# Attention denominators through memory, their product on GpSimd, and the second pair of maxima behind the values

## The chip, the cores and the metric

The kernel runs on one core of one Trainium2 chip. Its time is the device time of one execution in microseconds. Before the change three runs took 3303.7, 3310.28 and 3316.37 us, a median of 3310.28.

## The reference

Four layers work on 3327 tokens of 256 features, each behind a layer norm and added to its input: a graph layer over a dense adjacency matrix, a mixture of 8 experts, a second graph layer, and an attention layer followed by a second mixture. Only the attention is touched here:

```python
scores = jnp.einsum('bqhd,bkhd->bhqk', q, k) / np.sqrt(dk).astype(np.float32)
attn = jax.nn.softmax(scores, axis=-1)
ctx = jnp.einsum('bhqk,bkhd->bqhd', attn, v).reshape(B, S, D)
x = x + ctx @ wo + bo
```

There are 8 heads of 32 features. Every token attends to every token.

## The kernel before

The tokens are padded to 26 tiles of 128. In `attend` (from L1001) a block is a group of 4 heads (two groups) and 256 queries (13 chunks), so 26 blocks. A block has 13 cycles (c = 0 to 12), and a cycle handles two tiles of 128 keys.

In each cycle TensorE computes the scores of two key tiles, transposed, as keys by queries (L1109): a tile has two units of two heads, and there are three PSUM banks for units. ScalarE takes the exponential of each unit (L1215) into a ring of six tiles of probabilities. TensorE multiplies the values of the tiles of the cycle before by their probabilities (L1126, `values`). The denominators of 10 of the 26 tiles are added on TensorE by products with ones (L1115, `shares`); the other 16 are added up by GpSimd (POOL, L1091 and L1095), and their sum goes through TensorE once a block (`close`, in c = 0 of the next block).

The exponential needs a maximum to subtract. The maxima of a later block are computed ahead: TensorE multiplies queries by keys (L1147, and L1153 for the last 256 keys), two matmuls of 32 partitions to a job, and VectorE reduces the result over the keys (L1244, L1247). A cycle has two such jobs, for heads 0 and 1 and for heads 2 and 3. Jobs use the two halves of a PSUM tensor in turn, and a job waits until the job two before it has been reduced (`x_free`). The maxima become a row of the stacked queries by a small product in c = 10 (`row`, L1170) and two copies on ScalarE (L1227).

In c = 0 of the next block, when the accumulators are complete, ScalarE copies sums of values and denominators to SBUF (`oz`, L1233). Denominators stand there as [128, 256]: each head's row of 256 is repeated over its 32 partitions. In c = 1 to 4 VectorE inverts 64 columns of them (L1265) and multiplies (L1267) into `cx`. In c = 6 TensorE multiplies `cx` by the output weights (L1158), as one more job in the same PSUM tensor, and VectorE adds the result to x (L1253).

The order on each engine is written out by hand, in loops over the cycles; semaphores join the engines. `attention_jobs` (L965) lists the jobs of each cycle; maxima start 17 cycles before their block. On TensorE a cycle runs: three score units, both maxima jobs, the fourth score unit, the values, the output job, the row. SP (the queue of loads) waits for the last maxima of a block before it loads queries (L1050), and for the last scores of a block before it loads stacked queries (L1057).

Of the kernel before, what the change touches and what calls it, by code (L numbers as in the profile page):

```python
# [16 lines left out]
P = 128  # L17
# [940 lines left out]
POOL_ADDS = len(POOL_TILES) - 1  # L958
CYCLES = NT // 2
BLOCKS = HG * NCH  # L960
MAX_AHEAD, ROW_AT, DIVIDE_AT, DIVIDE_PARTS, OUT_AT = 17, 10, 1, 4, 6
K_PIECES = [(0, 7), (7, 14), (14, 20), (20, NT)]


# [36 lines left out]
def attend(nc, m, t, s):  # L1001


    jobs = attention_jobs()
    flat = [job for cycle in sorted(jobs) for job in jobs[cycle]]
    last_max = {job[2]: job[0] for job in flat if job[1] == "tail"}
    tile_unit, row_unit = score_units()
    S_BANKS = 3
# [5 lines left out]
    scored, taken, used = s("scored"), s("scores_taken"), s("probs_used")  # L1014
    x_made, x_free, max_made = s("x_made"), s("x_free"), s("max_made")
    pool_added, summed, evacuated, context = s("pool_added"), s("summed"), s("evacuated"), s("context")
    with ExitStack() as ctx:
        def sb(name, shape, dt=F32):
            return ctx.enter_context(nc.sbuf_tensor(named("at_" + name), shape, dt))
# [7 lines left out]
        pool_sum = sb("pool_sum", [P, 2, FOUR, CHUNK])  # L1027
        part_max, maxima = sb("part_max", [P, 2, FOUR, QT, NP // KEYS + 1]), sb("maxima", [P, FOUR * QT], BF16)
        oz, rden, cx = sb("oz", [P, 2, CHUNK]), sb("rden", [P, CHUNK]), sb("cx", [P, CHUNK])

        ps_s, ps_oz = pb("s", [P, S_BANKS, 2, CHUNK]), pb("oz", [P, 2, CHUNK])
        ps_x = pb("x", [P, 4, KEYS])
# [2 lines left out]
        @block.sync  # L1035
        def _(sp):
            def load_stack(hg, piece):
                cols = slice(K_PIECES[piece][0] * P, K_PIECES[piece][1] * P)
                for r, part in enumerate((0, 0, 1)):
                    sp.dma_start(kst[r * DK:(r + 1) * DK, :, cols].bitcast(F32),  # L1040
                                 m.qk[part, HG + hg, :, cols].rearrange("(h p) n -> p h n", p=DK)).then_inc(k_loaded[piece], 16)

            def load_keys(hg):
                sp.dma_start(keys[:, hg, :].bitcast(F32), m.qk[0, HG + hg]).then_inc(keys_loaded[hg], 16)

            def load_queries(g):
                hg, b = divmod(g, NCH)
                if g >= 2:
                    sp.wait_ge(x_made, last_max[g - 2] + 1)
                sp.dma_start(queries[:, g % 2, :].bitcast(F32), m.qk[0, hg, :, b * CHUNK:(b + 1) * CHUNK]).then_inc(queries_loaded[g % 2], 16)  # L1050

            def load_query_stack(g):
                hg, b = divmod(g, NCH)
                if g >= 2:
                    sp.wait_ge(scored, tile_unit[(g - 1) * NT - 1] + 2)
                for r, part in enumerate((0, 1, 0)):
                    sp.dma_start(qst[r * DK:(r + 1) * DK, g % 2, :, :].bitcast(F32),  # L1057
                                 m.qk[part, hg, :, b * CHUNK:(b + 1) * CHUNK].rearrange("(h p) n -> p h n", p=DK)).then_inc(q_loaded[g % 2], 16)

            load_queries(0)  # L1060
            load_keys(0)
            load_queries(1)
            load_query_stack(0)
            for piece in range(len(K_PIECES)):
                load_stack(0, piece)
            load_query_stack(1)
            sp.dma_start(wo[:], t["wo"]).then_inc(wo_loaded, 16)
            load_keys(1)
            load_queries(2)
            for g in range(2, BLOCKS):  # L1070
                if g + 1 < BLOCKS and g != NCH + 1:
                    load_queries(g + 1)
                load_query_stack(g)
                if g == NCH:
                    for piece, (_, end) in enumerate(K_PIECES):
                        if piece == 2:
                            load_queries(g + 2)
                        sp.wait_ge(scored, tile_unit[(NCH - 1) * NT + end - 1] + 2)
                        load_stack(1, piece)

        @block.gpsimd
        def _(pool):
            pool.memset(kst[STACK:STACK + 1].bitcast(F32), 1.0).then_inc(ones_row, 1)
            for g in range(BLOCKS):
                for n, k in enumerate(POOL_TILES[1:], 1):
                    tile = g * NT + k
                    pool.wait_ge(taken, tile_unit[tile] + 2)
                    if n == 1:
                        if g >= 2:
                            pool.wait_ge(summed, g - 1)  # L1090
                        pool.tensor_tensor(pool_sum[:, g % 2], probs[:, (g * NT + POOL_TILES[0]) % RING], probs[:, tile % RING],  # L1091
                                           ALU.add).then_inc(pool_added, 1)
                    else:
                        pool.wait_ge(pool_added, g * POOL_ADDS + n - 1)
                        pool.tensor_tensor(pool_sum[:, g % 2], pool_sum[:, g % 2], probs[:, tile % RING], ALU.add).then_inc(pool_added, 1)  # L1095

        @block.tensor
        def _(pe):
# [37 lines left out]
            def run(job):  # L1136
                u, kind, g, qt, hp, kc = job
                pair = u % 2 * 2
                if u >= 2:
                    pe.wait_ge(x_free, u - 1)  # L1140
                if kind == "max":
                    if qt == hp == kc == 0:
                        pe.wait_ge(queries_loaded[g % 2], g // 2 * 16 + 16)
                        pe.wait_ge(keys_loaded[g // NCH], 16)
                    for hh in range(2):
                        at = slice((2 * hp + hh) * DK, (2 * hp + hh + 1) * DK)
                        last = pe.matmul(ps_x[:, pair + hh, :], queries[at, g % 2, qt * P:(qt + 1) * P],  # L1147
                                         keys[at, g // NCH, kc * KEYS:(kc + 1) * KEYS], start=True, stop=True)
                elif kind == "tail":
                    for q in range(QT):  # L1150
                        for hh in range(2):
                            at = slice((2 * hp + hh) * DK, (2 * hp + hh + 1) * DK)
                            last = pe.matmul(ps_x[:, pair + hh, q * CHUNK:q * CHUNK + NP - kc * KEYS], queries[at, g % 2, q * P:(q + 1) * P],  # L1153
                                             keys[at, g // NCH, kc * KEYS:NP], start=True, stop=True)
                else:
                    pe.wait_ge(context, 2 * DIVIDE_PARTS * (g + 1))
                    for q in range(QT):
                        last = pe.matmul(ps_x[:, pair + q, 0:D], cx[:, q * P:(q + 1) * P], wo[:, g // NCH, :], start=True, stop=True)  # L1158
                last.then_inc(x_made, 1)
# [16 lines left out]
            for cycle in sorted(jobs):  # L1176
                g, c = divmod(cycle, CYCLES)
                if 0 <= g < BLOCKS:
# [2 lines left out]
                        pe.wait_ge(taken, row_unit[g] + 2)  # L1181
                    scores(g, 2 * c, (0, 1))
                    scores(g, 2 * c + 1, (0,))
                for job in jobs[cycle]:
                    if job[1] != "out":
                        run(job)
                if 0 <= g < BLOCKS:
                    scores(g, 2 * c + 1, (1,))
                if g >= 0 and c:
# [3 lines left out]
                elif g >= 1:  # L1193
                    values(g - 1, NT - 2)
                    values(g - 1, NT - 1)
                    close(g - 1)
                for job in jobs[cycle]:
                    if job[1] == "out":
                        run(job)
                if c == ROW_AT and 0 <= g + 1 < BLOCKS:  # L1200
                    row(g + 1)

# [1 line left out]
        def _(act):  # L1204
# [13 lines left out]
            for cycle in sorted(jobs):  # L1218
# [10 lines left out]
                if g >= 1 and c == 0:  # L1229
                    act.wait_ge(summed, g)  # L1230
                    if g >= 2:
                        act.wait_ge(context, 2 * DIVIDE_PARTS * (g - 1))
                    act.activation(oz[:], ps_oz[:], ACT.Copy).then_inc(evacuated, 1)  # L1233

        @block.vector
        def _(dve):
# [18 lines left out]
            for cycle in sorted(jobs):  # L1255
                g, c = divmod(cycle, CYCLES)
                for job in jobs[cycle]:
                    take(job)
                if g >= 1 and DIVIDE_AT <= c < DIVIDE_AT + DIVIDE_PARTS:
                    done = 2 * (DIVIDE_PARTS * (g - 1) + c - DIVIDE_AT)  # L1260
                    at = slice((c - DIVIDE_AT) * CHUNK // DIVIDE_PARTS, (c - DIVIDE_AT + 1) * CHUNK // DIVIDE_PARTS)
                    dve.wait_ge(evacuated, g)
                    if done:
                        dve.wait_ge(context, done)
                    dve.reciprocal(rden[:, at], oz[:, 1, at]).then_inc(context, 1)  # L1265
                    dve.wait_ge(context, done + 1)
                    dve.tensor_tensor(cx[:, at], oz[:, 0, at], rden[:, at], ALU.mult).then_inc(context, 1)  # L1267
            dve.wait_ge(x_free, len(flat))


# [34 lines left out]
class Memory:  # L1305


    def __init__(self, nc, ctx):
# [22 lines left out]
        self.slots1 = dram("slots1", [MOE1_CHUNKS * CHUNK + NP, D])  # L1331
        self.results0, self.results1 = dram("results0", [MOE0_CHUNKS * CHUNK, D]), dram("results1", [MOE1_CHUNKS * CHUNK, D])
        self.x_kept, self.qk = dram("x_kept", [P, NT * D]), dram("qk_parts", [2, 2 * HG, P, NP])


def program(nc, t, out, phases="gnn0 moe0 gnn1 att moe1"):
# [93 lines left out]
```

## Time and profile before

| | |
|---|---|
| median of 3 runs | 3310.28 us |
| the profiled execution's own time | 3309.5 us |
| its span | 3307.9 us |
| TensorE matmuls busy | 2545.2 us (77%) |
| VectorE busy | 2123.7 us (64%) |
| ScalarE busy | 1521.4 us (46%) |
| GpSimd busy | 1176.1 us (36%) |
| mean granted TensorE clock | 0.886 of full speed |

The span is one execution from the first to the last instruction. The attention stage with its lead-in takes roughly 1540 to 2823 us of it, and its 26 blocks start near 1576. PE is TensorE's matmuls, PEld its weight loads, DVE VectorE, ACT ScalarE, POOL GpSimd, SPq the queue that issues loads. "x6" is a number of merged instructions, and a bracket tells the idle time of the engine before an instruction and what ended it. Ends of matmuls are modelled, so starts are the safer numbers.

### The profile page before, as it was taken

How to read it: one execution, taken by the hardware profiler on the slowest of the kernel's cores; microseconds unless marked ns; L12 is line 12 of the kernel's file. 1: busy time of each engine (PE TensorE's matmuls, PEld its weight loads, DVE VectorE, ACT ScalarE, POOL GpSimd, SP SyncE). 2: the span in 40 equal slices, each digit the busy share in tenths (PEclk: the TensorE clock that was granted, in tenths of full speed). 3: DMA queues.
4: the chain of work that ended last, by engine and by line, in shares of the span. 5: the costliest groups of instructions: out<-in, count | busy, mean ns of one | idle time of the engine just before them, and what ended most of it. 6: DMA issues, size and time to landing. Idle time of an engine off the chain costs nothing. (4 is left out here: it accounts for less than half of the span.)

```text
span 3307.9 us, 54374 instructions
## 1 busy us (share of the span) xinstructions
PE 2545.2 (77%) x20856; PEld 1940.7 (59%) x20856; DVE 2123.7 (64%) x2826; ACT 1521.4 (46%) x2617; POOL 1176.1 (36%) x648
## 2 busy tenths in 40 slices
PE   0399732888882599583999999999999999318883
PEld 0388632888882488571555555555655555317883
DVE  7944521777773644644787777777777773426773
ACT  0233221666661333250666556555655656205661
POOL 0100024000005100011777777777777777230003
PEclk9999955999996799895899999999999999559997
DMA  9865203555552655245000000030000000115552
GB/s 406 362 221 173 77 28 145 209 219 205 200 205 73 232 172 173 81 147 149 8 14 14 9 12 14 14 71 12 14 9 13 14 13 1 42 53 214 210 217 98
DMA packets 140108, 375.94 MB, mean 114 GB/s; under 512 B 22032, under 2 KB 82704, under 8 KB 121872
## 3 DMA queue, kind: packets, MB, share of 16 engines
q1 hardware_dynamic: 122928, 319.82, 27.4%
q0 software_dynamic: 15696, 48.77, 4.1%
q10 hardware_dynamic: 1296, 4.75, 0.4%
q8 instruction: 129, 2.11, 0.3%
q14 instruction: 59, 0.48, 0.1%
HBM read 314.30 MB, written 58.98 MB: 113 GB/s over the span
## 5 line engine op out<-in xcount | busy, mean ns | idle before, releaser
L1095 POOL TENSOR_TENSOR at_pool_sum<-at_pool_sum,at_probs 128x1024 f32<-128x1024 f32 x364 | 863.8, 2373 | 206.2 <-ACT at_probs L1215 178.2
L1215 ACT ACTIVATE at_probs<-ps_s 128x512 f32<-128x512 f32 x1352 | 706.1, 603 | 444.3 <-PE ps_s L1109 430.8
L1244 DVE TENSOR_REDUCE at_part_max<-ps_x 128x2 f32<-128x1024 f32 x624 | 733.4, 1219 | 269.2 <-PE ps_x L1147 269.2
L1109 PE MATMUL ps_s<-at_qst,at_kst 97*128 97x256 f32 x2704 | 541.5, 322 | 5.3 <-ACT at_probs L1215 4.6
L1109 PEld LDWEIGHTS ps_s<-at_qst,at_kst 97*128 97x128 f32 x2704 | 389.3, 200 | 232.2 <-issue 109.7
L461 PE MATMUL ps_acc<-adj_hi,y_hi 128*128 128x512 f32 (+1 forms) x728 | 280.3, 385 | 230.8 <-DVE adj_lo L508 230.8
L1126 PE MATMUL ps_oz<-at_probs,k_xhat 128*32 128x256 f32 (+1 forms) x5408 | 416.7, 407 | 0.0
L508 DVE TENSOR_TENSOR adj_lo<-adj_raw,adj_hi 128x1024 fp32r<-128x1024 f32 (+1 forms) x182 | 207.6, 1148 | 241.1 <-ACT adj_hi L430 241.1
L430 ACT ACTIVATE adj_hi<-adj_raw 128x1024 fp32r<-128x1024 f32 (+1 forms) x182 | 181.8, 999 | 305.4 <-PE ps_acc L463 297.2
L732 PE MATMUL ps_ex_o<-ex_w_hi,ex_hid_hi 128*128 128x256 f32 x864 | 245.8, 285 | 75.9 <-DVE ex_hid_lo L811 69.6
L830 POOL DMA_DIRECT2D results<-ex_res x54 | 38.7, 717 | 727.8 <-DVE ex_res L817 727.8
L461 PEld LDWEIGHTS ps_acc<-adj_hi,y_hi 128*128 128x128 f32 x728 | 138.6, 190 | 258.7 <-issue 230.9
L462 PE MATMUL ps_acc<-adj_lo,y_hi 128*128 128x512 f32 (+1 forms) x728 | 277.5, 381 | 0.0
L463 PE MATMUL ps_acc<-adj_hi,y_lo 128*128 128x512 f32 (+1 forms) x728 | 277.5, 381 | 0.0
L1147 PE MATMUL ps_x<-at_keys,at_queries 32*128 32x512 f32 x1248 | 211.1, 525 | 86.2 <-DVE at_part_max L1244 45.0
L781 ACT ACTIVATE ex_hid<-ps_ex_h,ex_b 128x256 f32<-128x256 f32 x432 | 197.2, 475 | 172.1 <-PE ps_ex_h L734 148.0
L799 DVE TENSOR_TENSOR ex_w_lo<-ex_w,ex_w_hi 128x2048 fp32r<-128x2048 f32 x108 | 242.7, 2289 | 33.8 <-ACT ex_w_hi L771 33.8
L732 PE MATMUL ps_ex_h<-ex_rt_hi,ex_w_hi 128*128 128x256 f32 x864 | 245.4, 284 | 9.8 <-DVE ex_w_lo L799 9.8
L734 PE MATMUL ps_ex_h<-ex_rt_hi,ex_w_lo 128*128 128x256 f32 x864 | 242.6, 281 | 0.0
L733 PE MATMUL ps_ex_h<-ex_rt_lo,ex_w_hi 128*128 128x256 f32 x864 | 242.4, 281 | 0.0
L734 PE MATMUL ps_ex_o<-ex_w_hi,ex_hid_lo 128*128 128x256 f32 x864 | 240.5, 278 | 0.0
L733 PE MATMUL ps_ex_o<-ex_w_lo,ex_hid_hi 128*128 128x256 f32 x864 | 240.5, 278 | 0.0
(181 smaller groups left out, 4027.3 us busy)
## 6 DMA issues: line engine op xcount, KB each, us to landing
ex_w<-w SPq DMA_DIRECT2D x108, 1024.0 KB, 6.8
adj_raw<-adjT SPq DMA_DIRECT2D x156, 512.0 KB, 4.2
adj_rows<-adj SPq DMA_DIRECT2D x26, 1664.0 KB, 10.7
slots<-zeros POOLq DMA_DIRECT2D x27, 512.0 KB, 21.3
ex_rows<-slots SPq DMA_DIRECT2D x54, 256.0 KB, 2.9
results<-ex_res POOLq DMA_DIRECT2D x54, 256.0 KB, 2.7
at_qst<-qk_parts SPq DMA_DIRECT2D x78, 128.0 KB, 2.5
ex_b<-b SPq DMA_DIRECT2D x54, 128.0 KB, 2.1
```

What stands on the lines that cost most here:

```text
L461: pe.matmul(out, y_hi[:, k, cols], hi[:, g % PIECE_RING, at], start=k == 0, stop=False)
L462: pe.matmul(out, y_hi[:, k, cols], lo[:, g % PIECE_RING, at], start=False, stop=False)
L463: last = pe.matmul(out, y_lo[:, k, cols], hi[:, g % PIECE_RING, at], start=False, stop=k == NT - 1)
L732: pe.matmul(out, hi, by_hi, start=start, stop=False)
L733: pe.matmul(out, hi, by_lo, start=False, stop=False)
L734: return pe.matmul(out, lo, by_hi, start=False, stop=stop)
L799: dve.tensor_tensor(w_lo[:, k, layer, :], w[:, k, layer, :], w_hi[:, k, layer, :].bitcast(F32), ALU.subtract).then_inc(weights_lo, 1)
L1095: pool.tensor_tensor(pool_sum[:, g % 2], pool_sum[:, g % 2], probs[:, tile % RING], ALU.add).then_inc(pool_added, 1)
L1109: last = pe.matmul(ps_s[:, unit % S_BANKS, hh, :], kst[:, 2 * j + hh, k * P:(k + 1) * P], qst[:, g % 2, 2 * j + hh, :], start=True, stop=True)
L1126: last = pe.matmul(ps_oz[h * DK:(h + 1) * DK, 0, :], m.xhat[0:rows, k, (hg * FOUR + h) * DK:(hg * FOUR + h + 1) * DK], probs[0:rows, tile ...
L1215: act.activation(probs[:, tile % RING, 2 * j:2 * j + 2], ps_s[:, unit % S_BANKS], ACT.Exp, scale=scale).then_inc(taken, 1)
L1244: dve.tensor_reduce(part_max[:, g % 2, heads, qt, kc], ps_x[:, pair, :], AX.X, ALU.max).then_inc(x_free, 1)
```

## The change

1. VectorE no longer inverts and multiplies [128, 256] in four parts. SP stores the four rows of denominators (4 x 256) in memory and loads them as [128, 8]; VectorE inverts these in c = 4; SP stores the result and loads it back, each head's row broadcast to 32 partitions.
2. GpSimd multiplies [128, 256] in one instruction, ahead of its add of tile 15. The last block's product comes behind all adds.
3. The output job moves from c = 6 to c = 9.
4. On TensorE only the first job of a cycle stays between the score units. The second goes behind the values (and behind `close` in c = 0), ahead of the row; the output job follows it.
5. SP's loads are reordered: stacked queries of block g + 1 first, then the trip through memory of block g - 1, then queries of block g + 3; the reload of the key stack for the second head group is split around these.

```diff
-MAX_AHEAD, ROW_AT, DIVIDE_AT, DIVIDE_PARTS, OUT_AT = 17, 10, 1, 4, 6
+MAX_AHEAD, ROW_AT, INVERT_AT, MULTIPLY_AT, OUT_AT = 17, 10, 4, 15, 9
...
+            def invert_shares(g):
+                sp.wait_ge(evacuated, g + 1)
+                for h in range(FOUR):
+                    sp.dma_start(m.shares[0, h:h + 1, :], oz[h * DK:h * DK + 1, 1, :]).then_inc(moved, 16)
+                sp.wait_ge(moved, 80 * g + 64)
+                sp.dma_start(few[:], m.shares[0].rearrange("h (p e) -> (h p) e", p=DK)).then_inc(compact, 16)
+                sp.wait_ge(inverted, g + 1)
+                sp.dma_start(m.shares[1].rearrange("h (p e) -> (h p) e", p=DK), few_inverse[:]).then_inc(moved, 16)
+                sp.wait_ge(moved, 80 * g + 80)
+                if g:
+                    sp.wait_ge(context, g)
+                for h in range(FOUR):
+                    sp.dma_start(rden[h * DK:(h + 1) * DK, :], m.shares[1, h:h + 1, :].broadcast_to([DK, CHUNK])).then_inc(spread, 16)
+
+            for g in range(1, BLOCKS + 1):
+                if 2 <= g + 1 < BLOCKS:
+                    load_query_stack(g + 1)
+                invert_shares(g - 1)
+                if g == NCH - 1:
+                    reload_stack(0)
+                    reload_stack(1)
+                if g + 3 < BLOCKS:
+                    load_queries(g + 3)
+                if g == NCH - 1:
+                    reload_stack(2)
+                    reload_stack(3)
...
+            def multiply(g):
+                pool.wait_ge(spread, 64 * (g + 1))
+                if g:
+                    pool.wait_ge(x_made, out_job[g - 1] + 1)
+                pool.tensor_tensor(cx[:], oz[:, 0, :], rden[:], ALU.mult).then_inc(context, 1)
+
             for g in range(BLOCKS):
                 for n, k in enumerate(POOL_TILES[1:], 1):
+                    if g and k == MULTIPLY_AT:
+                        multiply(g - 1)
...
-                for job in jobs[cycle]:
-                    if job[1] != "out":
-                        run(job)
+                for job in jobs[cycle][:1]:
+                    run(job)
                 if 0 <= g < BLOCKS:
                     scores(g, 2 * c + 1, (1,))
...
-                for job in jobs[cycle]:
-                    if job[1] == "out":
-                        run(job)
+                for job in jobs[cycle][1:]:
+                    run(job)
...
-                if g >= 1 and DIVIDE_AT <= c < DIVIDE_AT + DIVIDE_PARTS:
-                    done = 2 * (DIVIDE_PARTS * (g - 1) + c - DIVIDE_AT)
...
-                    dve.reciprocal(rden[:, at], oz[:, 1, at]).then_inc(context, 1)
-                    dve.wait_ge(context, done + 1)
-                    dve.tensor_tensor(cx[:, at], oz[:, 0, at], rden[:, at], ALU.mult).then_inc(context, 1)
+                if g >= 1 and c == INVERT_AT:
+                    dve.wait_ge(compact, 16 * g)
+                    dve.reciprocal(few_inverse[:], few[:]).then_inc(inverted, 1)
```

## Rows read from the trace of the kernel before

**Rows 1.** L1233's instructions, 1626 to 2730.5 us: durations, first and last start.
```profile
L1233 ACT ACTIVATE at_oz<-ps_oz x24: 597/598/599, 1626.2 to 2727.6; 128x512 f32<-128x512 f32 x24
```

**Rows 2.** Stretches: length, busy time by engine, granted clock, DMA share, GB/s.
```profile
2064.00:2074.00 10.00, 8.62 (x74) 4.92 (x67) 9.17 (x11) 4.34 (x8) 7.49 (x4) 0.83 0.00 0
2074.00:2101.00 27.00, 26.98 (x300) 16.84 (x302) 19.94 (x19) 17.59 (x34) 20.24 (x10) 1.00 0.07 21
```

**Rows 3.** Waits, 1626 to 2816 us: total, times, longest.
```profile
PEld ps_x L1147 <- DVE at_part_max L1244: 54.9, 74, 1.0
...
PE ps_x L1147 <- DVE at_part_max L1244: 34.6, 50, 0.8
```

**Rows 4.** Timeline of TensorE in one block: start, duration, instructions.
```profile
2054.34 0.98 PE L1109 MATMUL ps_s<-at_qst,at_kst 97*128 97x256 f32 x6
...
2057.11 0.98 PE L1109 MATMUL ps_s<-at_qst,at_kst 97*128 97x256 f32 x6
...
2064.19 0.98 PE L1109 MATMUL ps_s<-at_qst,at_kst 97*128 97x256 f32 x6
...
2067.05 0.50 PE L1147 MATMUL ps_x<-at_keys,at_queries 32*128 32x512 f32 x2 [0.63 <-DVE at_part_max L1244]
2067.49 0.51 PE L1109 MATMUL ps_s<-at_qst,at_kst 97*128 97x256 f32 x2
...
2069.79 1.65 PE L1109 MATMUL ps_s<-at_qst,at_kst 97*128 97x256 f32 x6
...
2073.67 0.98 PE L1109 MATMUL ps_s<-at_qst,at_kst 97*128 97x256 f32 x6
...
2077.66 1.06 PE L1109 MATMUL ps_s<-at_qst,at_kst 97*128 97x256 f32 x6
...
2087.11 0.98 PE L1109 MATMUL ps_s<-at_qst,at_kst 97*128 97x256 f32 x6
...
2090.32 1.51 PE L1109 MATMUL ps_s<-at_qst,at_kst 97*128 97x256 f32 x6
...
2094.07 0.98 PE L1109 MATMUL ps_s<-at_qst,at_kst 97*128 97x256 f32 x6
...
2097.27 0.98 PE L1109 MATMUL ps_s<-at_qst,at_kst 97*128 97x256 f32 x6
2098.18 0.51 PE L1147 MATMUL ps_x<-at_keys,at_queries 32*128 32x512 f32 x4
2098.61 0.50 PE L1109 MATMUL ps_s<-at_qst,at_kst 97*128 97x256 f32 x2
...
2101.35 0.74 PE L1109 MATMUL ps_s<-at_qst,at_kst 97*128 97x256 f32 x4
```

**Rows 5.** Groups by form, 1626 to 2816 us: busy us, mean ns, idle before.
```profile
L1244 DVE TENSOR_REDUCE at_part_max<-ps_x 128x2 f32<-128x1024 f32 x566 | 666.3, 1219 | 215.1 <-PE ps_x L1147 215.1
...
L1267 DVE TENSOR_TENSOR at_cx<-at_oz,at_rden 128x64 f32<-128x64 f32 x100 | 108.0, 1080 | 3.4
...
L1265 DVE RECIPROCAL at_rden<-at_oz 128x64 f32<-128x64 f32 x100 | 54.0, 540 | 17.2 <-ACT at_oz L1233 16.9
```

**Rows 6.** Timeline of TensorE in block 25, which has no maxima.
```profile
2772.83 0.98 PE L1109 MATMUL ps_s<-at_qst,at_kst 97*128 97x256 f32 x6
2774.08 0.50 PE L1109 MATMUL ps_s<-at_qst,at_kst 97*128 97x256 f32 x2 [0.27 <-ACT at_probs L1215]
```

**Rows 7.** SP's issues in the timeline, and loads: KB each, median us to landing.
```profile
2095.94 1.25 SPq L1057 DMA_DIRECT2D at_qst<-qk_parts  x3
...
at_queries<-qk_parts SPq DMA_DIRECT2D x24, 128.0 KB, 2.1
```

**Rows 8.** Groups of POOL by form, 1626 to 2816 us.
```profile
L1095 POOL TENSOR_TENSOR at_pool_sum<-at_pool_sum,at_probs 128x1024 f32<-128x1024 f32 x350 | 830.5, 2373 | 199.6 <-ACT at_probs L1215 173.2 <-POOL at_pool_sum L1095 0.9
```

**Rows 9.** Timeline of all engines at the end of the last block.
```profile
2815.81 0.60 ACT L1233 ACTIVATE at_oz<-ps_oz 128x512 f32<-128x512 f32 x1 [2.74 <-PE ps_oz L1115]
...
2819.77 0.23 DVE L1267 TENSOR_TENSOR at_cx<-at_oz,at_rden 128x64 f32<-128x64 f32 x1
```

More of the change, by code:

```diff
@@ L1005, in attend @@
     flat = [job for cycle in sorted(jobs) for job in jobs[cycle]]
+    out_job = {job[2]: job[0] for job in flat if job[1] == "out"}
     last_max = {job[2]: job[0] for job in flat if job[1] == "tail"}
@@ L1016, in attend @@
     pool_added, summed, evacuated, context = s("pool_added"), s("summed"), s("evacuated"), s("context")
+    moved, compact, inverted, spread = s("shares_moved"), s("shares_compact"), s("shares_inverted"), s("shares_spread")
     with ExitStack() as ctx:
@@ L1029, in attend @@
         oz, rden, cx = sb("oz", [P, 2, CHUNK]), sb("rden", [P, CHUNK]), sb("cx", [P, CHUNK])
+        few, few_inverse = sb("few", [P, FOUR * CHUNK // P]), sb("few_inverse", [P, FOUR * CHUNK // P])
         ps_s, ps_oz = pb("s", [P, S_BANKS, 2, CHUNK]), pb("oz", [P, 2, CHUNK])
@@ L1069, in _, with reload_stack @@
             load_queries(2)
[L1070 to L1079, printed above, removed]
+            load_queries(3)
+            def reload_stack(piece):
+                sp.wait_ge(scored, tile_unit[(NCH - 1) * NT + K_PIECES[piece][1] - 1] + 2)
+                load_stack(1, piece)
+            def invert_shares(g):
[23 more added lines that the diff above has]
+                    reload_stack(3)
         @block.gpsimd
@@ L1095, in _ @@
                         pool.tensor_tensor(pool_sum[:, g % 2], pool_sum[:, g % 2], probs[:, tile % RING], ALU.add).then_inc(pool_added, 1)
+            multiply(BLOCKS - 1)
         @block.tensor
@@ L1155, in run @@
                 else:
-                    pe.wait_ge(context, 2 * DIVIDE_PARTS * (g + 1))
+                    pe.wait_ge(context, g + 1)
                     for q in range(QT):
@@ L1231, in _ @@
                     if g >= 2:
-                        act.wait_ge(context, 2 * DIVIDE_PARTS * (g - 1))
+                        act.wait_ge(context, g - 1)
                     act.activation(oz[:], ps_oz[:], ACT.Copy).then_inc(evacuated, 1)
@@ L1258, in _ @@
                     take(job)
-                if g >= 1 and DIVIDE_AT <= c < DIVIDE_AT + DIVIDE_PARTS:
-                    done = 2 * (DIVIDE_PARTS * (g - 1) + c - DIVIDE_AT)
[L1261 to L1264, printed above, removed]
-                    dve.reciprocal(rden[:, at], oz[:, 1, at]).then_inc(context, 1)
-                    dve.wait_ge(context, done + 1)
-                    dve.tensor_tensor(cx[:, at], oz[:, 0, at], rden[:, at], ALU.mult).then_inc(context, 1)
+                if g >= 1 and c == INVERT_AT:
+                    dve.wait_ge(compact, 16 * g)
+                    dve.reciprocal(few_inverse[:], few[:]).then_inc(inverted, 1)
             dve.wait_ge(x_free, len(flat))
@@ L1333, in __init__ @@
         self.x_kept, self.qk = dram("x_kept", [P, NT * D]), dram("qk_parts", [2, 2 * HG, P, NP])
+        self.shares = dram("shares", [2, HEADS // HG, CHUNK])
 def program(nc, t, out, phases="gnn0 moe0 gnn1 att moe1"):
```

## The prediction

> **What bounds the kernel now.** I read the page first, then stretches of the attention stage, the waits in it, and the order of TensorE's work, because all the edits lie there. Twenty-four copies of the accumulators to SBUF run from 1626.2 to 2727.6 us [rows 1]: 23 blocks in 1101.4, or 47.89 us a block. From 2074 to 2101, half a block, TensorE is busy for 26.98 of 27 us at full clock; in the ten microseconds before it, where VectorE inverts and multiplies, TensorE is busy for 8.62 and the granted clock is 0.83 [rows 2]. So TensorE sets the pace, except in about four cycles of each block, where it waits for VectorE to free the maxima's PSUM (54.9 us at the weight loads and 34.6 at the matmuls, partly the same time [rows 3]) and then runs below full clock.
>
> I price a block without those waits from starts of the first score matmul of each cycle [rows 4]. A cycle with two value tiles and no denominators takes 2057.11 - 2054.34 = 2.77 us (three: c = 1, 4, 7); with one set of denominators 2097.27 - 2094.07 = 3.20 (six: c = 2, 3, 5, 8, 9, 12); c = 6 with the output product 2077.66 - 2073.67 = 3.99; c = 10 with the row 3.21; c = 11, whose scores wait for the row's copies, 3.75; c = 0 with the closing sums 2101.35 - 2097.27 = 4.08. Sum: 8.31 + 19.20 + 3.99 + 3.21 + 3.75 + 4.08 = 42.54. The mean block is 47.89, so 5.35 are waits and the half clock they bring: c = 4 alone takes 2069.79 - 2064.19 = 5.60 where 2.77 is its own work. Taken over blocks 1 to 24 (block 24's last four cycles and block 25 have no maxima; I count 7 for block 24) this is 23 x 5.35 + 7 = 130 us. That is the most that the change can give back.
>
> **Why VectorE is late, and what removes it.** A pair of reductions takes 2 x 1219 ns of a 3.2 us cycle. In c = 1 to 4 come a reciprocal of 540 ns and a product whose mean is 1080 ns for 64 columns (100 each, 108.0 + 54.0 us [rows 5]). 2.44 + 1.62 = 4.06 us do not fit in 2.77 or 3.20. Afterwards VectorE has one reciprocal of 8 columns a block (an estimate from 540 ns for 64: 0.07 by proportion, up to 0.54; I take 0.2) behind both maxima of c = 4. Both reductions then fit in every cycle. The second pair of maxima, now behind the values, finds its PSUM free: the same half was filled a whole cycle earlier and needs some 0.6 + 1.2 us. I take all 130 us as gained, bounds 80 (the waits go only in part, and the clock still falls) and 130.
>
> **What splitting the maxima costs.** Each cycle issues two jobs: two matmuls on partitions 0 to 63 and two on 64 to 127. Adjacent, the four start at 2098.18 and the scores behind them start at 2098.61: 0.43 us for four. At the other end of VectorE's wait the second two alone start at 2067.05 and the scores follow at 2067.49: 0.44 for two [rows 4]. So the two jobs run side by side, and one alone takes as long as both. The first job keeps its place between scores and still costs 0.43; the second is 0.43 on TensorE that did not exist. Nothing hides it, since TensorE is the bound. Nor does the first slot get shorter in trade: without any maxima, in block 25, the fourth score unit starts 2774.08 - 2772.83 = 1.25 us after the first, held by ScalarE [rows 6], against 1.34 with them. There are 23 x 13 + 9 = 308 such cycles after block 0, so 308 x 0.43 = +132 us. Bounds: 0.22 (a pair costs only its streaming: the scores of 256 columns are half as long as the maxima's 512, and half of 0.43 is the least I can read) to 0.54 (with another 0.1 at the change of operation). I take 0.43 because it is measured in front of the same successor.
>
> Two statements of the Trainium skill disagree here. The Trainium skill, "TensorE: Matmul & The Clock Gate", section "Back-to-back issue gap", gives 518 cycles at full clock for a 512-column matmul, 0.216 us; by it the added pairs would cost 308 x 0.216 = 67 us, and the change would win. The Trainium skill, "TensorEngine Tiling (Array Packing)", section "Key Properties", says that changing the tiling mode drains the engine; the values (four tiles of 32 columns), the maxima (tiles of 32 rows) and the scores are three modes, and the new order adds a fifth change to four a cycle. The 0.44 us of a lone pair is on the side of the second.
>
> **Block 0** gets 13 split pairs too: +5.6, less small waits that go, +5 (bounds 2 to 8, its first cycles waiting for VectorE and running at half clock). **Steady state together:** -130 + 132 + 5 = +7.
>
> **The trip through memory.** SP waits for the copy of block g (now about 0.3 us into c = 1, since a pair now lies between the closing sums and the next scores), then issues four rows to memory, one load as 128x8, one store, four broadcasts. Issues are 1.25 / 3 = 0.42 us apart, and a transfer lands 2.1 us after its issue when the queues are idle [rows 7]. Legs: 4 rows 1.26 + 2.1 = 3.4; load 2.1; VectorE 0.2; store 2.1; broadcasts 3.4; four handoffs at 0.1; POOL's product 2373 ns / 4 = 0.6 [rows 8]. Sum 12.2. In a block, the loaded sums are there near 6 us after c = 1 starts, VectorE asks for them at about 15, the broadcasts land near 22, POOL asks at about 24 (end of its add of tile 13), and the output product at c = 9 needs them at 31. So all of it lies beside other work; POOL has 35.6 us of adds in a block of 48 and takes 0.6 more. If POOL did wait, its adds would hold buffers that ScalarE needs only three cycles later. On SP the loads of query stacks come ahead of this trip and the loads of queries behind it, with most of a block to spare; the reload of the second key stack starts up to three cycles later at block 12, and its first piece is needed seven cycles after that. The output product moves from c = 6 to 9 at the same 0.79.
>
> At the very end nothing covers the trip. Now the copy ends at 2815.81 + 0.60 = 2816.41 and the last product at 2820.00: 3.6 us [rows 9]. Then 12.2: +8.6, I take +9 (bounds +6 with transfers of 1.5 us, +14 with 3.4 each).
>
> **Sum.** -130 + 132 + 5 + 9 = +16 us on a profiled execution of 3309.5 us (span 3307.9), 3325.5. The median of the three runs is 3310.3, 0.8 higher: **3326 us**.
>
> **The rivals.**
> *A, the lone pair is cheap* (faster). The 0.44 at 2067.05 might belong to restarting after a wait. Then a pair behind values costs about 0.22, the splits 68 + 3, and the sum is -130 + 71 + 9 = -50: 3260. For it: 512 columns at 2.4 GHz are 0.213. Against it: four at once take no less than 0.43 either, in nearly every undisturbed cycle. A pair at 0.33 would give 3295. 18% for A and its halfway cases.
> *B, the clock stays low* (slower). The waits go, but TensorE still falls to the 1.2 GHz level once a block. The waits gone would be worth some 80, not 130: +66, 3376. Against it: the clock was 1.00 from 2074 to 2101 with waits of about 0.5 at the row; it fell only beside VectorE's waits. 8%.
> *C, memory is late* (slower). If the four legs take over 30 us instead of 12, TensorE waits at c = 9 for the product and the scores stop; this decides from about 5 us a leg. At 3 us late in 24 blocks, +72 more: 3398. Against it: 2.1 us landings and DMA under a tenth busy. 5%.
> *D, it doesn't do what it says*: VectorE's waits move to other cycles, by the out job shifting which half of the PSUM comes next. At 0.2 us in half of the cycles +31: 3357. 6%.
>
> **How the numbers follow.** The likeliest case has 63% and its own range is 3308 to 3345 (0.03 us a pair is 9 us, block 0 and the end 4 each, waits left 5). A measurement of this kernel tells some 0.5%, 16.5 us, from no change; my 16 sits on that edge, so I split the case 30 slower, 30 same, 3 faster. With A 15 faster and 3 same, and B, C and D slower: faster 0.18, same 0.33, slower 0.49. The range 3287 to 3355 leaves out full A, B and C.
>
> **What would show it.** After the change: cycles of 3.63 us (3.20 + 0.43) and 3.20 (2.77 + 0.43), equal in every block, a block of 48.1 us; lone pairs whose next scores start 0.43 later; the waits of the maxima for VectorE under 10 us in total; granted clock 1.00 through the stage; reciprocals of well under 0.5 us; the last product some 12 us after the last copy. I am wrong if a cycle with one set of denominators is near 3.42 us (A), if the granted clock still dips each block (B), or if POOL or TensorE waits for the product (C).

## The result and the profile after

Eight runs of the changed kernel have a median of 3328.4 us (3325.9 to 3335.0), eight of the kernel before 3310.4. The ratio is 1.0057, 95% interval 1.0045 to 1.0069: slower by 0.6%. The profiled execution took 3327.36 us, its span is 3325.7 us against 3307.9.

First the copies of the accumulators, which answer to [rows 1], then a stretch of ten blocks, which answers to [rows 2].

```profile
L1265 ACT ACTIVATE at_oz<-ps_oz x24: 597/597/597, 1634.5 to 2744.5; 128x512 f32<-128x512 f32 x24
```

```profile
2100.00:2600.00 500.00, 499.72 (x4850) 295.26 (x4846) 337.30 (x299) 294.76 (x569) 372.72 (x165) 1.00 0.11 26
```

A block takes 1110.0 / 23 = 48.26 us; it was 47.89. TensorE never waits for long any more, 499.72 of 500 us busy, and the granted clock is 1.00 where it used to dip. So the waits are gone and the block is still longer: TensorE has more to do in it. The waits for VectorE's reductions, which answer to [rows 3] (here 1634 to 2790 us, weight loads only; the group of the matmuls, 34.6 us before, has no entry left):

```profile
PEld ps_x L1181 <- DVE at_part_max L1276: 39.1, 95, 0.4
```

These are weight loads that come a little later; none of the matmuls behind them waits. The order on TensorE, which answers to the last rows of [rows 4], over one cycle with one set of denominators (start, duration, instructions):

```profile
2109.31 0.98 PE L1143 MATMUL ps_s<-at_qst,at_kst 97*128 97x256 f32 x6
2110.22 0.49 PE L1181 MATMUL ps_x<-at_keys,at_queries 32*128 32x512 f32 x2
2110.64 0.50 PE L1143 MATMUL ps_s<-at_qst,at_kst 97*128 97x256 f32 x2
...
2111.96 0.61 PE L1160 MATMUL ps_oz<-at_probs,k_xhat 128*32 128x256 f32 x8
2112.51 0.50 PE L1181 MATMUL ps_x<-at_keys,at_queries 32*128 32x512 f32 x2
2112.94 0.97 PE L1143 MATMUL ps_s<-at_qst,at_kst 97*128 97x256 f32 x6
```

The cycle is 2112.94 - 2109.31 = 3.63 us, 0.43 more than 3.20. The pair between the scores holds them up for 2110.64 - 2110.22 = 0.42, as four matmuls did; the pair behind the values for 0.43 again.

VectorE and GpSimd, by form over the same stretch, answer to [rows 5, 8]:

```profile
L1276 DVE TENSOR_REDUCE at_part_max<-ps_x 128x2 f32<-128x1024 f32 x567 | 695.0, 1226 | 338.9 <-PE ps_x L1181 318.8
...
L1293 DVE RECIPROCAL at_few_inverse<-at_few 128x8 f32<-128x8 f32 x24 | 4.6, 192 | 0.0
```

```profile
L1113 POOL TENSOR_TENSOR at_cx<-at_oz,at_rden 128x256 f32<-128x256 f32 x24 | 17.4, 727 | 0.0
```

The reciprocal and the product have no idle time before them: the trip through memory is on time in each of these 24 blocks. How much time is left, in one of them:

```profile
2093.08 0.73 POOL L1113 TENSOR_TENSOR at_cx<-at_oz,at_rden 128x256 f32<-128x256 f32 x1
2100.54 1.13 PE L1192 MATMUL ps_x<-at_wo,at_cx 128*128 128x256 f32 x4
```

The product ends at 2093.81, and TensorE asks for it 6.7 us later. The one exposed trip is at the very end, which answers to [rows 9]:

```profile
2828.89 0.60 ACT L1265 ACTIVATE at_oz<-ps_oz 128x512 f32<-128x512 f32 x1 [3.48 <-PE ps_oz L1149]
2829.51 1.10 SPq L1082 DMA_DIRECT2D shares<-at_oz  x4
2831.49 0.34 SPq L1084 DMA_DIRECT2D at_few<-shares  x1
2833.06 0.20 DVE L1293 RECIPROCAL at_few_inverse<-at_few 128x8 f32<-128x8 f32 x1 [17.02 <-DMA at_few<-shares]
2833.29 0.34 SPq L1086 DMA_DIRECT2D shares<-at_few_inverse  x1
2834.72 1.71 SPq L1091 DMA_DIRECT2D at_rden<-shares  x4
2837.92 0.72 POOL L1113 TENSOR_TENSOR at_cx<-at_oz,at_rden 128x256 f32<-128x256 f32 x1 [9.79 <-DMA at_rden<-shares]
```

From the end of the copy to the end of the product it is 2838.64 - 2829.49 = 9.15 us, against 3.6.

Where 17.8 us of span went, from the copies (26 of them, first and last start 1634.5 and 2828.9; before 1626.2 and 2815.8): the last copy starts 13.1 us later, of which 8.3 stand ahead of the first copy and 4.8 between first and last. Of the 8.3, 2.6 come from before the blocks (the first score starts at 1578.48 instead of 1575.87, and the first maxima are late by as much; the changed kernel's order of loads doesn't cause it, since experiments 1 and 3, which keep that order, start at 1575.5 and 1576.2), and 5.7 from block 0. The end adds 5.5. Together 18.6; the stages behind give 0.8 back.

### The profile page after: what moved, and what is told of

Read it like the earlier page. It is cut to its first block and busy times, and to the rows that moved or that the text cites. A ratio compares the mean times of both kernels' runs of the same rounds, so it can differ in the third digit from the quotient of the medians.

```text
span 3325.7 us, 54425 instructions
## 1 busy us (share of the span) xinstructions
PE 2591.9 (78%) x20856; PEld 1953.4 (59%) x20856; DVE 2002.1 (60%) x2644; ACT 1515.6 (46%) x2617; POOL 1193.1 (36%) x674
## 5 line engine op out<-in xcount | busy, mean ns | idle before, releaser
L1276 DVE TENSOR_REDUCE at_part_max<-ps_x 128x2 f32<-128x1024 f32 x624 | 762.1, 1225 | 397.6 <-PE ps_x L1181 376.6
L1247 ACT ACTIVATE at_probs<-ps_s 128x512 f32<-128x512 f32 x1352 | 698.4, 603 | 447.1 <-PE ps_s L1143 446.5
L1143 PE MATMUL ps_s<-at_qst,at_kst 97*128 97x256 f32 x2704 | 517.5, 311 | 4.8 <-ACT at_probs L1247 4.0
L1143 PEld LDWEIGHTS ps_s<-at_qst,at_kst 97*128 97x128 f32 x2704 | 368.8, 189 | 169.6 <-ACT at_probs L1247 85.1
L1160 PE MATMUL ps_oz<-at_probs,k_xhat 128*32 128x256 f32 (+1 forms) x5408 | 392.1, 386 | 0.0
L1181 PE MATMUL ps_x<-at_keys,at_queries 32*128 32x512 f32 x1248 | 321.4, 513 | 52.3 <-DMA at_wo<-wo 41.2
L1181 PEld LDWEIGHTS ps_x<-at_keys,at_queries 32*128 32x128 f32 x1248 | 118.7, 187 | 230.0 <-issue 123.9
```

Of the source, the lines that this page charges most:

```text
L1143: last = pe.matmul(ps_s[:, unit % S_BANKS, hh, :], kst[:, 2 * j + hh, k * P:(k + 1) * P], qst[:, g % 2, 2 * j + hh, :], start=True, stop=True)
L1160: last = pe.matmul(ps_oz[h * DK:(h + 1) * DK, 0, :], m.xhat[0:rows, k, (hg * FOUR + h) * DK:(hg * FOUR + h + 1) * DK], probs[0:rows, tile ...
L1247: act.activation(probs[:, tile % RING, 2 * j:2 * j + 2], ps_s[:, unit % S_BANKS], ACT.Exp, scale=scale).then_inc(taken, 1)
L1276: dve.tensor_reduce(part_max[:, g % 2, heads, qt, kc], ps_x[:, pair, :], AX.X, ALU.max).then_inc(x_free, 1)
```

## The experiments

What I took into them: a maxima job alone costs TensorE as much as two side by side (theory); the rivals were that the split is cheap and something else sets the block's length, and that the split was needed for the waits to go. Time ratios are to the kernel before, run beside each experiment on the same chip (its medians there are 3306.6 to 3310.1 us), and are the numbers to compare between experiments. A block is the mean of the 23 between the first and the twenty-fourth copy of the accumulators.

**1. Adjacent again.** The changed kernel, part 4 of the change undone:

```diff
-                for job in jobs[cycle][:1]:
-                    run(job)
+                for job in jobs[cycle]:
+                    if job[1] != "out":
+                        run(job)
...
-                for job in jobs[cycle][1:]:
-                    run(job)
+                for job in jobs[cycle]:
+                    if job[1] == "out":
+                        run(job)
```

> The changed kernel with one part undone: both maxima jobs of a cycle stand next to each other again, between the score units; the trip through memory, GpSimd's product and the output job at c = 9 stay. Theory (a job alone costs TensorE 0.43 us, as much as two side by side; VectorE's waits are gone for good): 320 cycles x 0.43 = 138 us less, some 12 us of small waits behind the short cycles come back (0.17 us, three a block); about 3203 us, a block near 43.3 us, granted clock 1.00. Rival 1 (splitting is cheap, and the block of 48.26 us is set by something else, such as ScalarE or GpSimd's adds and product): within 10 us of 3328. Rival 2 (the split was needed to take VectorE's waits away): 3290 to 3320, with waits for the maxima at c = 4 and 5 and a granted clock that dips once a block.

Measured: 3203.2 us, ratio 0.9686 (0.9664 to 0.9709). Copies and a stretch of the stage:

```profile
L1267 ACT ACTIVATE at_oz<-ps_oz x24: 598/598/599, 1625.9 to 2622.8; 128x512 f32<-128x512 f32 x24
```

```profile
2000.00:2400.00 400.00, 399.76 (x4314) 247.59 (x4306) 291.51 (x268) 261.72 (x508) 336.16 (x149) 1.00 0.12 29
```

A block is 996.9 / 23 = 43.34 us, at full clock, with the output product and the trip through memory as in the change. Both rivals fall. The change without the split is worth 103 us against the kernel before of the same runs (3306.6); the split takes 1.0057 - 0.9686 = 3.7% of 3310, or 123 us. A small wait is left behind each short cycle:

```profile
2105.35 0.98 PE L1143 MATMUL ps_s<-at_qst,at_kst 97*128 97x256 f32 x6
2106.26 0.67 PE L1181 MATMUL ps_x<-at_keys,at_queries 32*128 32x512 f32 x4
...
2108.73 0.98 PE L1143 MATMUL ps_s<-at_qst,at_kst 97*128 97x256 f32 x6
```

This cycle takes 3.38 us, where 3.20 is its own work.

**2. The split alone.** The kernel before with only part 4 of the change (the diff above, the other way round).

> The kernel before with the split alone: the second maxima job goes behind the values, VectorE still inverts and multiplies in c = 1 to 4, no trip through memory, output job at c = 6. Theory: every cycle gets 0.43 us longer, VectorE's 4.06 us a cycle in c = 1 to 4 is still more than 3.2 to 3.6, so 1 to 2 us of waits a block remain; a block of 49 to 50 us, 3310 + 40 = about 3350 us (3335 to 3370). Rival (a job alone is cheap, 0.22 us): the waits mostly go and the time is 3270 to 3300. Rival (all the loss of the change is in the trip through memory): 3310 or less.

Measured: 3433.1 us, ratio 1.0386 (1.0353 to 1.0419), a block of 1217.9 / 23 = 52.95. The direction is the theory's, the size is not: I had thought that the longer cycles would swallow most of VectorE's lateness, 1 to 2 us of waits a block instead of 5.35 of waits and lower clock. They swallow nearly nothing: 52.95 less the 48.13 of its own work is 4.8. The 23 blocks of this kernel, and then those of the kernel before:

```profile
1631.40:2849.30 1217.90, 1186.35 (x10766) 688.89 (x10766) 877.81 (x828) 661.78 (x1266) 818.22 (x346) 0.93 0.06 15
```

```profile
1626.20:2727.60 1101.40, 1067.68 (x10765) 644.97 (x10766) 860.13 (x828) 660.90 (x1266) 818.90 (x346) 0.95 0.06 17
```

TensorE's gaps are (1217.90 - 1186.35) / 23 = 1.37 us a block against 1.47, and the clock costs more: 7% of 52.95 is 3.7 us where 5% of 47.89 is 2.4 (estimates from the two mean clocks). So my 1 to 2 us fit the gaps alone; what I had left out is the lower clock. Two stretches that follow one another in this kernel, and a third:

```profile
1684.00:1700.00 16.00, 15.16 (x154) 8.78 (x152) 12.69 (x12) 9.40 (x19) 11.50 (x5) 0.99 0.00 1
1700.00:1716.50 16.50, 16.50 (x93) 8.48 (x93) 8.35 (x11) 4.94 (x9) 9.76 (x5) 0.50 0.01 1
2181.20:2194.40 13.20, 11.46 (x107) 6.85 (x105) 12.50 (x13) 6.41 (x12) 11.20 (x6) 1.00 0.01 1
```

TensorE waited 0.84 us for a reduction at 1699.13 and then ran 16.5 us at the 1.2 GHz level without a gap (16.50 of 16.50 busy). In the kernel before, the stretch of lower clock ends within the ten microseconds of [rows 2]. In the third stretch TensorE has gaps of 1.74 us in 13.2 and keeps its full clock, so a wait doesn't always lower it. What lowers it, and why it stays low for longer here, I have not tested; it is the part of this result that stays open.

So the split costs about the same whichever way the division is done: 3.9% or 128 us here, 123 with the trip through memory.

**3. Both jobs behind the values.** The changed kernel; the first of the two loops of part 4 is gone:

```diff
-                for job in jobs[cycle][:1]:
-                    run(job)
...
-                for job in jobs[cycle][1:]:
+                for job in jobs[cycle]:
                     run(job)
```

> The changed kernel with both maxima jobs behind the values, next to each other, none between the score units. Theory: the pair costs 0.43 us behind the values, and the slot between the third and the fourth score unit is then filled by a wait for ScalarE of about 0.37 us (block 25, which has no maxima, shows cycles of 3.14 and 2.68 to 2.71 us), so cycles are 3.57 and 3.13 and a block 47.5: 18 us less than the changed kernel, about 3310. Rival (the changes of operation are what costs, and TensorE makes two fewer of them a cycle here with nothing in their place): about 3328 - 138 = 3190.

Measured: 3328.8 us, ratio 1.0064 (1.0042 to 1.0087), where I expected 3310. The stretch of c = 8 to 10 of a block:

```profile
2091.82 0.51 PE L1187 MATMUL ps_x<-at_keys,at_queries 32*128 32x256 f32 x8
2092.26 0.98 PE L1143 MATMUL ps_s<-at_qst,at_kst 97*128 97x256 f32 x6
2093.53 0.50 PE L1143 MATMUL ps_s<-at_qst,at_kst 97*128 97x256 f32 x2 [0.29 <-ACT at_probs L1245]
...
2095.40 0.51 PE L1181 MATMUL ps_x<-at_keys,at_queries 32*128 32x512 f32 x4
2097.22 1.13 PE L1192 MATMUL ps_x<-at_wo,at_cx 128*128 128x256 f32 x4 [1.32 <-DVE at_part_max L1274]
2098.00 1.06 PE L1143 MATMUL ps_s<-at_qst,at_kst 97*128 97x256 f32 x6
```

The mechanism held: the slot between the score units, empty now, is filled by a wait for ScalarE (2093.53 - 2092.26 = 1.27 us from the first score to the fourth unit, as in [rows 6]), and the four matmuls cost 0.44 behind the values. An ordinary cycle is 3.57 us. What I had overlooked is c = 9: the output job needs the PSUM half that was filled just before it, and waits 1.32 us for VectorE. That takes the gain back: a block is 1118.6 / 23 = 48.63 us, where I expected 47.5. TensorE waits for about a tenth of the stage, and its clock stays at 1.00:

```profile
1640.00:2740.00 1100.00, 989.05 (x10576) 590.07 (x10572) 715.86 (x658) 644.94 (x1245) 822.43 (x364) 1.00 0.08 20
```

The rival, 3190, falls: the slot between the scores was not a place where maxima cost anything, and for that reason it is the place to put them.

**4. The lone job twice.** The changed kernel; the second job of 512 keys issues its matmuls twice:

```diff
-                    for hh in range(2):
-                        at = slice((2 * hp + hh) * DK, (2 * hp + hh + 1) * DK)
-                        last = pe.matmul(ps_x[:, pair + hh, :], queries[at, g % 2, qt * P:(qt + 1) * P],
+                    for _ in range(1 + hp):
+                        for hh in range(2):
+                            at = slice((2 * hp + hh) * DK, (2 * hp + hh + 1) * DK)
+                            last = pe.matmul(ps_x[:, pair + hh, :], queries[at, g % 2, qt * P:(qt + 1) * P],
```

> The changed kernel with the matmuls of the second maxima job (heads 2 and 3, the 512-key ones) issued twice, same operands and same output; the result is the same. Some 300 such jobs lie in the stretch that TensorE bounds. Theory (a job alone is 0.213 us of streaming and about 0.21 of a fixed cost at the change of operation): + 300 x 0.213 = +64 us, about 3392. Rival (a job's streaming itself takes 0.43 us, because two matmuls of 32 rows run at half rate or one behind the other): +128 us, about 3456.

Measured: 3405.0 us, ratio 1.0298 (1.0274 to 1.0322), +77. Around the first maxima behind the closing sums:

```profile
2102.77 0.62 PE L1149 MATMUL ps_oz<-at_pool_sum,k_ones 128*32 128x256 f32 x8
2103.31 0.73 PE L1182 MATMUL ps_x<-at_keys,at_queries 32*128 32x512 f32 x4
2103.98 0.97 PE L1143 MATMUL ps_s<-at_qst,at_kst 97*128 97x256 f32 x6
```

Four matmuls on the same 64 partitions take 2103.98 - 2103.31 = 0.67 us, 0.24 more than two. A block is 1173.9 / 23 = 51.04, and (51.04 - 48.26) / 12 = 0.23 a job. The 77 us are more than the 64 that I expected, since I had counted only the jobs in the stretch that TensorE bounds: 23 blocks give 64, the first copy is 9.6 us later than in the changed kernel, and the last blocks give 2. So of the 0.43 of a lone job a little over half is its streaming, and 0.2 is a fixed cost that comes once, where the operation changes. The rival of 0.43 of streaming falls.

**5. The last block divided on VectorE.** Experiment 1, and in the last block no trip through memory:

```diff
-                invert_shares(g - 1)
+                if g < BLOCKS:
+                    invert_shares(g - 1)
...
-            multiply(BLOCKS - 1)
...
+                if g == BLOCKS and c == 0:
+                    dve.wait_ge(evacuated, BLOCKS)
+                    dve.wait_ge(context, BLOCKS - 1)
+                    dve.reciprocal(rden[:], oz[:, 1, :]).then_inc(inverted, 1)
+                    dve.wait_ge(inverted, BLOCKS)
+                    dve.tensor_tensor(cx[:], oz[:, 0, :], rden[:], ALU.mult).then_inc(context, 1)
-                if g >= 1 and c == INVERT_AT:
+                if 1 <= g < BLOCKS and c == INVERT_AT:
```

> As the kernel with both maxima jobs adjacent (3203 us), and the last block alone is divided on VectorE in two instructions of 256 columns, without the trip through memory. The trip at the end of the changed kernel takes 9.1 us from the end of the copy to the end of the product. Theory (nothing covers it there): VectorE needs about 2.1 + 0.5 us, so 6 us less: 3197 us. Rival (the trip's end is hidden by the start of the next stage): 3203.

Measured: 3197.5 us, ratio 0.9656 (0.9643 to 0.9669), 5.7 less than experiment 1. The two were not run side by side and their intervals overlap a little, so this alone doesn't show the 5.7; it agrees with the 5.5 us read from the trace.

**6. Reciprocals on VectorE, only the product on GpSimd.** Experiment 1 without any trip through memory:

```diff
-                pool.wait_ge(spread, 64 * (g + 1))
+                pool.wait_ge(inverted, 4 * (g + 1))
...
-                invert_shares(g - 1)
...
-                if g >= 1 and c == INVERT_AT:
-                    dve.wait_ge(compact, 16 * g)
-                    dve.reciprocal(few_inverse[:], few[:]).then_inc(inverted, 1)
+                if g >= 1 and 1 <= c < 5:
+                    at = slice((c - 1) * CHUNK // 4, c * CHUNK // 4)
+                    dve.wait_ge(evacuated, g)
+                    if c == 1 and g >= 2:
+                        dve.wait_ge(context, g - 1)
+                    dve.reciprocal(rden[:, at], oz[:, 1, at]).then_inc(inverted, 1)
```

> Jobs adjacent, no trip through memory: VectorE inverts 64 columns in each of c = 1 to 4 as in the kernel before, GpSimd multiplies 128x256 ahead of its add of tile 15. Theory (it was the product that made VectorE late, because it stands up to 2.4 us beside GpSimd's adds; the reciprocals, 0.54 us each, nearly fit): VectorE has 2.44 + 0.54 = 2.98 us of work in cycles of 2.77 and 3.20, 0.3 to 0.8 us of waits a block more than with memory, the end 6 us shorter: 3200 to 3215 us, clock 1.00 throughout the stage. Rival (any 0.5 us on VectorE in these cycles brings the waits and the half clock back): 3240 to 3290.

Measured: 3194.6 us, ratio 0.9650 (0.9637 to 0.9664), the fastest version found, together with experiment 5, from which these runs don't part it.

```profile
L1266 ACT ACTIVATE at_oz<-ps_oz x24: 597/598/598, 1625.9 to 2622.7; 128x512 f32<-128x512 f32 x24
```

```profile
L1297 DVE RECIPROCAL at_rden<-at_oz 128x64 f32<-128x64 f32 x100 | 53.9, 542 | 13.5 <-ACT at_oz L1266 13.5
```

A block is 996.8 / 23 = 43.34 us, the same as with the trip through memory, though VectorE does 100 reciprocals of 542 ns again. I had charged 0.3 to 0.8 us a block for them; they cost nothing. So what made VectorE late was the product and not the reciprocals, and the trip through memory brings nothing that moving the product doesn't. This kernel also keeps the output job at c = 9 and the new order of loads; neither was tested by itself.

Why a product of 64 columns took so long on VectorE can be read in the kernel before:

```profile
2062.27 2.38 POOL L1095 TENSOR_TENSOR at_pool_sum<-at_pool_sum,at_probs 128x1024 f32<-128x1024 f32 x1 [0.27 <-ACT at_probs L1215]
```

```profile
2062.33 2.40 DVE L1267 TENSOR_TENSOR at_cx<-at_oz,at_rden 128x64 f32<-128x64 f32 x1
```

The product starts 0.06 us after GpSimd's add and ends 0.08 us after it. So it is with all 74 of the 104 products that start while an add runs: each ends 0.08 to 0.09 us after the end of that add. The other 30 take 0.22 to 0.23 us. So the add doesn't slow the product; the product is held until the add has ended. Whether VectorE would have been on time with products of 0.23 us was not tested.

**7. Two adjacent jobs on the same partitions.** Experiment 1 with another order of the list of maxima:

```diff
-    full = [("max", qt, hp, kc) for kc in range(NP // KEYS) for qt in range(QT) for hp in range(2)]
+    full = [("max", qt, hp, kc) for kc in range(NP // KEYS) for hp in range(2) for qt in range(QT)]
```

> As the kernel with adjacent jobs and the trip through memory (3203 us), but the list of maxima is ordered so that the two jobs of a cycle take the same two heads and thus the same 64 partitions, for the two halves of the queries. Adjacency and the number of changes of operation stay; only the side by side of partitions 0 to 63 and 64 to 127 goes. Theory (a pair is 0.213 us of streaming, and two pairs overlap only on different partitions): 0.64 instead of 0.43 us for the four matmuls, 308 x 0.213 = 66 us more, about 3269 us. Rival (the overlap doesn't depend on partitions, and what the split cost was the extra changes of operation alone): 3203.

Measured: 3248.8 us, ratio 0.9814 (0.9783 to 0.9844), 46 us more than experiment 1 (42 by the ratios). A block is 1044.5 / 23 = 45.41 us, 2.07 more. One cycle:

```profile
2089.86 0.98 PE L1143 MATMUL ps_s<-at_qst,at_kst 97*128 97x256 f32 x6
2090.77 0.73 PE L1181 MATMUL ps_x<-at_keys,at_queries 32*128 32x512 f32 x4
2091.43 0.50 PE L1143 MATMUL ps_s<-at_qst,at_kst 97*128 97x256 f32 x2
```

The four matmuls take 2091.43 - 2090.77 = 0.66 us instead of 0.43, as the theory has it. Only 46 and not 66 us follow, because longer cycles do away with most of the small waits of experiment 1: a cycle behind a short one takes 3.43 us here, its own 3.20 and the 0.23, against 3.38 there. Adjacency without different partitions saves the fixed cost and loses the overlap.

**8. Experiment 6 with the split.** The diff of experiment 1, the other way round, on experiment 6.

> The kernel with reciprocals on VectorE and the product on GpSimd (3195 us, no trip through memory), with the second maxima job behind the values as in the change. Theory (the split costs 0.43 us a cycle whatever the division is): +125 us, about 3320. Rival (the split costs only in company of the trip through memory): under 3230.

Measured: 3316.9 us, ratio 1.0026 (1.0010 to 1.0042), a block of 1110.0 / 23 = 48.26, exactly the changed kernel's. The split costs 1.0026 - 0.9650 = 3.8%, or 124 us, here too.

Mean block and median time, by the way of dividing and the order of the jobs:

| division | jobs adjacent | second job behind the values |
|---|---|---|
| VectorE, both steps | 47.89 us, 3310 | 52.95 us, 3433 |
| VectorE inverts, GpSimd multiplies | 43.34 us, 3195 | 48.26 us, 3317 |
| through memory, GpSimd multiplies | 43.34 us, 3203 | 48.26 us, 3328 |

## Why the prediction was right

*The waits of 5.35 us a block go, -130.* Right for the changed kernel: its block of 48.26 is the sum of 48.13 that I gave, and 0.13 more. Not quite the right account of which part does it. With adjacent jobs a block is 43.34, not 42.54, because 0.17 us behind each short cycle and 0.24 behind the output product stay. So the division's share is 47.89 - 43.34 = 4.55 us a block. The split, 13 x 0.43 = 5.6 us of its own, makes a block only 48.26 - 43.34 = 4.92 longer, since it does away with most of the rest. And within the division it is the product, not the reciprocal (experiment 6).

*A lone pair costs 0.43 us, +132.* Right: 0.43 in the trace. With block 0 that would make 138 us for the whole split, and it measures 123 (experiment 1), 128 (2) and 124 us (8); in 1 and 8 the small waits of 0.7 us a block that the split does away with are the difference. Experiments 4 and 7 show what the 0.43 is made of: 0.23 us of streaming, which is hidden only beside a job on the other 64 partitions, and 0.2 us fixed. So the two statements that the prediction set against each other add up. The Trainium skill, "TensorE: Matmul & The Clock Gate", section "Back-to-back issue gap", gives 0.216 us for an isolated matmul of 512 columns; the repeated pair took 0.24 in the trace and 0.23 by the block. The Trainium skill, "TensorEngine Tiling (Array Packing)", section "Key Properties", says that a change of the tiling mode drains the engine, without a price; it may be the other 0.2. The traces show that this is paid at a change of operation; that the mode is its cause no run here isolates.

*Block 0, +5*: 5.7. *Nothing in the steady state waits for memory*: right; the product stands without idle time before it in every block but the last. *The end, +9*: the term was too large. It is 5.5, just under the lower bound of 6: the trip takes 9.15 us and not 12.2. The four rows take 2.0 us to the next issue instead of 3.4, the load 1.6 and the store 1.4 instead of 2.1 each, the broadcasts 3.2 instead of 3.4. *The sum*: +16 forecast; +17.8 of span measured, of which 2.6 come from ahead of the stage and aren't the change's. So 16 was met by +15, and the right side of the 0.5% edge was partly luck: 0.49 for slower and 0.33 for no change said as much.

*The signs.* Cycles of 3.63 and 3.19 us, a clock of 1.00 and short reciprocals (192 ns) are there. Waits for VectorE under 10 us are there for the matmuls, not for the weight loads (39.1); the last product comes 9.15 us after the last copy and not 12.

*The rivals.* A fell by the trace and experiments 1 and 4. B is interesting: the clock stayed at 1.00 in the changed kernel, but experiment 2 shows that the split and a low clock can go together for long. C did not occur, with 6.7 us to spare at the output product. D did not occur; the output job's shift of the PSUM halves costs 0.1 to 0.2 us in c = 10 alone.

## What to carry to other kernels

Before moving one of two neighbouring operations on TensorE, read whether they overlap: start of the group to start of the next, for two and for one. If one costs as much as two, moving it doubles the price, and relief of another engine by the move must be worth that; here the relief was to be had from the engine's own work, by taking away the one operation that stood behind another engine. A wait of the bound engine costs its own length and can cost more: in experiment 2 the lower clock took some 3.7 us a block beside 1.4 of gaps, in experiment 3 gaps of 111 us in 1100 took nothing beside themselves. Read the granted clock of the stretch before pricing a wait. Before giving a small operation to an engine, see what it will stand beside: here a product of 0.23 us was held for up to 2.4.

## What the hardware showed that was not expected

- Small products on VectorE (128x64, 224 to 226 ns when they start with GpSimd idle) ended only when a running add of GpSimd had ended, 0.08 to 0.09 us after it in all 74 cases, up to 2420 ns after their start. Reciprocals of the same size took 533 to 554 ns whatever GpSimd did. Moving the product and leaving the reciprocals gave the same block as moving both.
- After one wait of 0.84 us the granted clock stayed at its lower level for 16.5 us in which TensorE was always busy (experiment 2). In experiment 3 it stayed at full speed with a wait of 1.32 us in each block and 0.3 us in nearly each cycle.
- A load of 4 KB as 128x8 landed 1.6 us after its issue in the median, and broadcasts of 32 KB in 1.8.
- Two adjacent pairs of 32-row matmuls on different partitions took 0.43 us, as one pair alone did; two pairs on the same partitions took 0.66.
